# A transformer block in float32: the bias band written once, the clears spread, the last two batches sent to all experts

## The edit

Three things. The band is written once; the shifted copies come from reading it along its diagonals, which gives each row's copy in reversed order of partitions, so the constants that are multiplied with it are reversed too, and GpSimd's fills stand behind the first norm. Each clear has to wait for a turn_max of a later group. Batches 14 and 15 aren't sorted: every expert is applied to all 512 tokens, each product is scaled by the token's weight for that expert (0 for six of the eight), and GpSimd adds it up. The start times of sets 3 to 6 differ as well.

```diff
+WHOLE = (5, 6)
+WHOLE_BATCHES = [SETS[k][0] for k in WHOLE]
+TILES = [EXPERTS if k in WHOLE else 2 * T // TILE * len(batches) + EXPERTS - 1 for k, batches in enumerate(SETS)]
...
+def whole_steps(k, first, dt):
+    out = [(first + dt * (n - WBUF + 1.7) if n >= WBUF else first - 0.15, ("fetch_w", k, n)) for n in range(EXPERTS)]
+    for n in range(EXPERTS):
+        out += [(first + dt * (n + 0.4 * half), ("wide", k, n, half)) for half in range(HALVES)]
+        out += [(first + dt * (n + 1.3), ("narrow", k, n))]
+    return out
...
-             (26.9, 0.1, (31.1, 31.3, 31.5)), (30.4, 0.055, (32.1, 32.2)), (31.8, 0.03, (32.5,)), (32.7, 0.02, (33.2,))]
+             (26.9, 0.1, (30.8, 31.0, 31.2)), (30.2, 0.045, (31.535, 31.685)), (31.45, 0.07, ()), (32.4, 0.05, ())]
...
-    steps.insert(steps.index(("load", 0)) + 1, ("band",))
+    at = steps.index(("load", 0)) + 1
+    steps[at:at] = [("table",), ("band",), ("band_read",)]
+    steps.insert(steps.index(("norm", 0, 0)) + 1, ("fills",))
...
+    elif kind == "clear":
+        k = 4 + 10 * a[1] // CLEARS + 12 * a[0]
+        out += [(("turn_max", *ATTENTIONS[k // GROUPS], k % GROUPS), "sp"), (("fills",), "pool")]
...
-        band_bounce = scratch("band_bounce", [P, H, BAND], F32)
+        band_bounce = scratch("band_bounce", [H, BAND], F32)
...
-                    sp.dma_start(band_bounce.rearrange("r h m -> h r m"),
-                                 band.unsqueeze(1).broadcast_to([H, P, BAND])).then_inc(band_written, 16)
+                    sp.dma_start(band_bounce, band).then_inc(band_written, 16)
+
+                def band_back(s):
+                    def along(first, n, heads, step, width):
+                        return bass.AP(tensor=band_bounce.tensor, offset=band_bounce.offset + first, ap=[[1, n], [step, heads], [1, width]])
                     sp.wait_ge(band_written, 16)
-                    sp.dma_start(bias_whole, bass.AP(tensor=band_bounce.tensor, offset=band_bounce.offset + P - 1,
-                                                     ap=[[H * BAND - 1, P], [BAND, H], [1, NEAR]])).then_inc(band_read, 16)
+                    sp.dma_start(bias_whole, along(0, P, H, BAND, NEAR)).then_inc(band_read, 16)
...
                 def fetch_w(s, k, n):
...
+                    if k in WHOLE:
+                        sp.dma_start(wbuf[:, i % WBUF, :], din["expert_weights"][n, :, :]).then_inc(w_in[i % WBUF], 16)
+                        return
...
-                            ins = transpose(slot[:, 0, NEAR * i + P * half:NEAR * i + P * half + P],
-                                            bias_whole[:, h + i, P * (1 - half):P * (2 - half)], eye[:, :])
+                            ins = mm(slot[:, 0, NEAR * i + P * half:NEAR * i + P * half + P],
+                                     bias_whole[:, h + i, P * (1 - half):P * (2 - half)], eye_turned, start=True, stop=True)
...
             @block.tensor
...
+                def wide(s, slot, k, n, half):
+                    i = TILE_AT[k, n]
+                    pe.wait_ge(w_in[i % WBUF], 16 * (i // WBUF + 1))
+                    pe.wait_ge(hT_ready, turn["to_channels", SETS[k][0], 2])
+                    for j in range(2):
+                        col = HID * j + P * half
+                        ins = mm(slot[:, j, :], wbuf[:, i % WBUF, col:col + P], hT[2][:, :], start=True, stop=True)
+                    ins.then_inc(wide_up, 1)
+
+                def narrow(s, slot, k, n):
+                    i = TILE_AT[k, n]
+                    pe.wait_ge(wide_done, turn["wide", k, n, HALVES - 1])
+                    for t in range(NT):
+                        for j in range(HALVES):
+                            col = 2 * HID + C * j
+                            ins = mm(slot[:, 0, P * t:P * t + P], wide_hidden[:, n % 2, j, P * t:P * t + P], wbuf[:, i % WBUF, col:col + C],
+                                     start=(j == 0), stop=(j == HALVES - 1))
+                    ins.then_inc(narrow_done, 1)
...
             @block.scalar
...
+                def wide(s, slot, k, n, half):
+                    act.wait_ge(wide_up, turn[s])
+                    if turn[s] == 1:
+                        act.wait_ge(maxed[0], heads(B - 1, GROUPS - 1, PIECES - 1))
...
+                    nc.scalar.activation(wide_gated[:, turn[s] % 2, :], slot[:, 0, :], ACT.Tanh, scale=0.5).then_inc(wide_tanh, 1)
+
+                def narrow(s, slot, k, n):
...
+                    for t in range(NT):
+                        ins = nc.scalar.activation(weighed[turn[s] % 2][:, t, :], slot[:, 0, P * t:P * t + P], ACT.Copy,
+                                                   scale=weights[:, t, n:n + 1])
...
             @block.gpsimd
...
+                def fills(s):
+                    nc.gpsimd.memset(y_tiles[:, 0, :, :], 0.0).then_inc(tiles_cleared, 1)
...
+                def narrow(s, k, n):
+                    i = WHOLE.index(k)
+                    pool.wait_ge(narrow_weighed, turn[s])
+                    step(nc.gpsimd.tensor_tensor(total[i], u2[:, :, :] if n == 0 else total[i], weighed[turn[s] % 2], ALU.add))
...
             @block.vector
...
+                def wide(s, k, n, half):
...
+                    nc.vector.scalar_tensor_tensor(both, both, 1.0, slot[:, 0, :], ALU.add, ALU.mult).then_inc(wide_gated_ready, 1)
...
+                    nc.vector.tensor_tensor(wide_hidden[:, n % 2, half, :], both, slot[:, 1, :], ALU.mult).then_inc(wide_done, 1)
```

More of the change, by code:

```diff
@@ L78 @@
 END = len(ATTENTIONS)
-TILES = [2 * T // TILE * len(batches) + EXPERTS - 1 for batches in SETS]
+WHOLE = (5, 6)
+WHOLE_BATCHES = [SETS[k][0] for k in WHOLE]
+TILES = [EXPERTS if k in WHOLE else 2 * T // TILE * len(batches) + EXPERTS - 1 for k, batches in enumerate(SETS)]
+SORTED_TILES = sum(n for k, n in enumerate(TILES) if k not in WHOLE)
 TILE_AT = {t: i for i, t in enumerate((k, n) for k in range(len(SETS)) for n in range(TILES[k]))}
 TILE_LIST = list(TILE_AT)
-CHUNK_AT = {c: i for i, c in enumerate((k, c) for k in range(len(SETS)) for c in range(-(-TILES[k] // CHUNK)))}
+CHUNK_AT = {c: i for i, c in enumerate((k, c) for k in range(len(SETS)) if k not in WHOLE for c in range(-(-TILES[k] // CHUNK)))}
 CHUNK_LIST = list(CHUNK_AT)
@@ L193, in batch_steps @@
                       + [(s0 - 0.99, ("stack_in", b, 0)), (s0 - 0.9, ("project_v", b, 0))])
-    back = output_steps(b, 0) + [("stats", b, 1), ("norm", b, 1), ("spill", b, 0), ("stats", b, 2), ("norm", b, 3)]
+    back = (output_steps(b, 0) + [("stats", b, 1), ("norm", b, 1)] + [("spill", b, 0)] * (b < B - 1)
+            + [("stats", b, 2), ("norm", b, 3)])
     if near(b):
@@ L208, in batch_steps @@
     last = b == SETS[k][-1]
-    chains.append(spread(output_steps(b, 1), s1 + 0.02 * (b == B - 1), s1 + 0.2) + spread(mix, s1 + mix_at, s1 + sort_at - 0.02)
+    chains.append(spread(output_steps(b, 1), s1 + 0.02 * (b == B - 1), s1 + 0.2))
+    if k in WHOLE:
+        chains.append(spread([m for m in mix if m is None or m[0] not in ("rank", "place", "spill")], s1 + mix_at, s1 + sort_at))
+        chains.append(whole_steps(k, tiles_at, dt))
+        end = tiles_at + dt * (EXPERTS + 0.5)
+        if b < B - 1:
+            chains.append([(end - 0.15, ("recall_x1", b))])
+        chains.append([(end + 0.01 * i, s) for i, s in enumerate((("stats", b, 5), ("norm", b, 5), ("store", b)))])
+        return [s for chain in chains for s in at_breaks(chain)]
+    chains.append(spread(mix, s1 + mix_at, s1 + sort_at - 0.02)
                   + ([(s1 + sort_at - 0.01, ("plan", k))] if last else [])
-                  + spread([("scatter", b, i) for i in range(2 * NT)], s1 + sort_at, s1 + sort_at + (0.5 if b < 14 else 0.2)))
+                  + spread([("scatter", b, i) for i in range(2 * NT)], s1 + sort_at, s1 + sort_at + 0.5))
     if last:
@@ L299, in parts_of @@
         "down": [("pe", 0.65, 0), ("act", 0.28, 0)],
+        "wide": [("pe", 0.95, 0), ("act", 0.65, 0), ("dve", 1.35, 0)],
+        "narrow": [("pe", 1.0, 0), ("act", 1.2, 0), ("pool", 1.2, 0)],
+        "recall_x1": [("sp", 0.5, 3.5)],
         "fetch_w": [("sp", 0.6, 3.6)],
@@ L303, in parts_of @@
         "load": [("sp", 0.5, 4.5)],
-        "band": [("sp", 50.0, 12.0)],
+        "table": [("sp", 1.4, 2.5), ("dve", 0.2, 0)],
+        "band": [("pe", 1.5, 0), ("dve", 0.55, 0), ("sp", 0.4, 2.5)],
+        "band_read": [("sp", 3.2, 10.0)],
+        "fills": [("pool", 9.5, 0)],
         "stack_in": [("sp", 1.8, 10.5)],
@@ L347, in needs @@
         out += [(("split", b, l, i, 2), "sp") for i in range(2)]
-        if older:
-            out.append((("exp", *older, GROUPS - 1, PIECES - 1), "pe"))
+        out.append((("exp", *older, GROUPS - 1, PIECES - 1), "pe") if older else (("fills",), "pool"))
     elif kind == "turn_max":
@@ L362, in needs @@
     elif kind == "fetch_w":
-        out.append((("plan", b), "dve"))
+        if b not in WHOLE:
+            out.append((("plan", b), "dve"))
         old = TILE_AT[a] - WBUF
         if old >= 0:
```

(136 more changed lines are left out.)

71 lines of the change are left out of this document (47 added, 24 removed).

## What the kernel has to compute

```python
# first attention: bias depends on i - j alone
bias = rel_bias_table[bucket].transpose(2, 0, 1)
att = (einsum('bhid,bhjd->bhij', q, k) + bias[None]) * (1.0 / sqrt(D))
att = softmax(where(causal, att, -inf))
x = x + _layernorm(attention_out)
...
# second block: attention, then experts
x = x + attention(layernorm(x))
h = layernorm(x).reshape(b * t, d)
topk_scores, topk_idx = top_k(h @ gate_w, 2)
topk_probs = softmax(topk_scores)
weight = sum(one_hot(topk_idx, 8) * topk_probs[..., None], axis=1)
hid = silu(einsum('td,edh->eth', h, w1)) * einsum('td,edh->eth', h, w2)
out = einsum('etd,te->td', einsum('eth,ehd->etd', hid, w3), weight)
```

## Where the time went without the edit

| what | value |
|---|---|
| time, median of 3 | 2237.05 us (2236.91 to 2243.55) |
| the profiled execution, its own time | 2241.83 us |
| its span | 2240.0 us |
| PE busy over the span | 1712.1 us (76%) |
| DVE, ACT, POOL busy | 1409.5, 1053.5, 1046.8 us |
| PE busy in 0 to 120 us | 30.71 us |
| PE busy in 2000 to 2050, 2050 to 2080 us | 40.64, 19.10 us |
| PE busy in 2080 to 2140, 2140 to 2180, 2180 to 2240 us | 31.51, 2.18, 24.35 us |
| granted clock, 80 to 100 and 100 to 120 us | 0.59, 0.50 |
| DMA share, 0 to 30, 30 to 60, 60 to 80, 80 to 100, 100 to 120 us | 0.84, 0.91, 0.85, 1.11, 1.10 |

### Its profile

How to read it: one execution, slowest core, us unless ns; L and a number is a source line. 1 busy time by engine, 2 the same in 40 slices (tenths; PEclk the granted TensorE clock), 3 DMA queues, 4 the chain that set the end, 5 groups by cost and what they waited for, 6 DMA issues and landing times. The chain is left out here.

```text
span 2240.0 us, 61021 instructions
## 1 busy us (share of the span) xinstructions
PE 1712.1 (76%) x22737; PEld 1086.8 (49%) x22737; DVE 1409.5 (63%) x4745; ACT 1053.5 (47%) x1721; POOL 1046.8 (47%) x1469
## 2 busy tenths in 40 slices
PE   1368687978877988878798978889877968868513
PEld 0135354544454655545454645555554736545413
DVE  1654777777657666856767685767667666547322
ACT  0136355564545555535455554545545544535201
POOL 3405435363615353453646464463626453556532
PEclk9579799998989989989899999989998989989757
DMA  8942433533254445455544535455544545374433
GB/s 157 244 116 56 108 74 63 108 79 90 80 124 109 102 103 121 100 121 125 124 115 114 122 101 142 101 130 122 120 115 117 147 119 129 105 199 134 149 101 108
DMA packets 215621, 262.90 MB, mean 117 GB/s; under 512 B 29544, under 2 KB 173833, under 8 KB 209185
## 3 DMA queue, kind: packets, MB, share of 16 engines
q1 hardware_dynamic: 203500, 240.25, 44.6%
q0 software_dynamic: 8192, 16.79, 2.7%
q10 hardware_dynamic: 3636, 1.96, 0.3%
HBM read 157.93 MB, written 98.63 MB: 115 GB/s over the span
## 5 line engine op out<-in xcount | busy, mean ns | idle before, releaser
L1393 ACT ACTIVATE probs<-banks 128x1024 f32<-128x1024 f32 (+2 forms) x768 | 664.0, 880 | 475.2 <-PE banks L1181 270.4
L1667 DVE TENSOR_REDUCE top<-banks 128x2 f32<-128x768 f32 (+3 forms) x384 | 393.0, 1042 | 159.0 <-PE banks L1149 156.1
L1143 PE MATMUL banks<-k_stack,q_stack 60*128 60x384 bf16 (+3 forms) x2048 | 295.3, 320 | 126.7 <-DMA q_stack<-q_bounce 59.9
L1204 PE MATMUL single<-probs,v_aug 128*32 128x512 f32 (+3 forms) x4096 | 387.8, 468 | 5.0 <-ACT probs L1393 4.3
L1170 PE MATMUL banks<-q_stack,k_stack 63*128 63x512 bf16 (+3 forms) x2048 | 309.8, 313 | 74.4 <-ACT probs L1393 23.5
L1536 POOL CAST m_parts<-top 128x16 bf16<-128x16 f32 x128 | 32.9, 257 | 577.5 <-DVE top L1667 319.8
L1260 PE MATMUL banks<-hT_tile,wbuf 128*128 128x128 f32 x1416 | 214.4, 300 | 31.6 <-issue 21.2
L1684 DVE CUSTOM_DVE_ANT_0 near_sum<-banks,bias_qk,far_max 128x256 f32<-128x256 f32 x512 | 227.6, 482 | 9.1
L1553 POOL DMA_INDIRECT h_sorted<-normed,rows_u x128 | 131.4, 1027 | 198.0 <-DMA h_sorted<-normed,rows_u 131.2
L1260 PEld LDWEIGHTS banks<-hT_tile,wbuf 128*128 128x128 f32 x1416 | 186.5, 206 | 59.8 <-issue 39.2
L1673 DVE TENSOR_REDUCE far_max<-banks 128x2 f32<-128x256 f32 (+1 forms) x256 | 141.6, 553 | 108.5 <-PE banks L1143 107.8
(11 more groups left out here) (157 smaller groups left out, 2960.2 us busy)
## 6 DMA issues: line engine op xcount, KB each, us to landing
wbuf<-in_expert_weights SPq DMA_DIRECT2D x177, 384.0 KB
k_stack<-k_bounce SPq DMA_DIRECT2D x64, 384.0 KB, 7.9
q_stack<-q_bounce SPq DMA_DIRECT2D x64, 384.0 KB, 9.3
k_bounce<-k_parts SPq DMA_DIRECT2D x64, 192.0 KB
q_bounce<-q_parts SPq DMA_DIRECT2D x64, 192.0 KB
h_sorted<-y_tiles SPq DMA_DIRECT2D x48, 256.0 KB, 3.8
h_tiles<-h_sorted SPq DMA_DIRECT2D x177, 64.0 KB
y_sorted<-y_tiles SPq DMA_DIRECT2D x39, 256.0 KB, 4.1
```

What stands on the lines that cost most here:

```text
L1143: ins = mm(slot[:, e, keys * pr:keys * (pr + 1)], q_stack[p][rows(e, FIXED), pair, P * tile:P * tile + P], k_stack[p][rows(e, FIXED), pair ...
L1204: ins = mm(single[32 * j:32 * j + 2 * VCOL, P * kt:T], v_flat[WHEN[b, l] % 2][:, at:at + 2 * VCOL], probs[:, prob_index(b, l, g, kt) % PBU ...
L1393: nc.scalar.activation(dst, src, ACT.Exp, scale=SCALE).then_inc(exp_done, 1)
L1667: nc.vector.tensor_reduce(dst, scores, AX_X, ALU.max).then_inc(maxed[1], 1)
```

## Timing with the edit

Faster: a run takes 4.0% less time than it did.

The changed kernel takes 2149.57 us (median; 2144.8 to 2159.39) against 2240.3 us (the median of the kernel before with a fourth execution): a ratio of 0.960, 95% interval 0.955 to 0.965, so 90 us less. Its profiled execution has a span of 2152.5 us.

What follows compares the result with a forecast made beforehand. Bounds: at the start waits for the 128-fold band write and the clears, at the end sorting behind older gathers on GpSimd. 2237 us less 47 (start) and 70 (end) gives 2120 us, range 2092 to 2152 us.

Steps and rivals of the forecast that it cites:

- 47 us less from the start: Start of the kernel: band written once and clears held back, less what is given back, about 47 us gained.
- 70 us less from the end: End of the kernel: dense experts need no scatter, plan or gather; span ends at 2166 us, some 70 us gained.
- 25 to 30 us from the band: Start: written once instead of 128-fold, the band is back some 25 to 30 us sooner, and the projections move with it.
- 25 us from the clears: Start: clears held back in SyncE's queue free about 25 us more before the first exponential.
- 8 us given back later: After the start: maxima compete with the first exponentials and clears run beside attention, costing 8 us.
- The last attention, forecast 26 us longer: Last attention: part of batch 14's 41 us of dense products does not fit idle time, pushing it from 2072.16 to about 2098 us.
- about 20 us of idle TensorE: Window 2000 to 2073 us: TensorE idles about 20 us, where part of batch 14's 41 us fits.
- Behind the last attention, forecast 68 us: Tail: 10 us norm and turning, 41 us experts, 17 us clock, stalls and last norm and store.
- The price of an expert: Dense experts on TensorE: six amounts of 512 columns at 0.86 us each, 5.2 us per expert, 83 us for 16.
- Sorting behind gathers on GpSimd: End: last batch's expert tiles start only at 2176.86 us, after sorting behind older gathers on GpSimd.
- a way to a slower kernel: Dense products at half clock after attention, 164 us from 2083 us, and clears eating the start's gain: 2259 us; slower 0.02.

Runs made afterwards that it cites:

- run 29: Not a label, from "In that run 29 clears": changed kernel without the waits that hold the clears back; 2179.52 us, ratio 0.974.

## Looking back

### Why the forecast came near as a sum, and which step of it missed

The kernel went from 2240 to 2150 us because two waits left the path: some 48 us at the start, in which attention waited for the band's 128-fold write and for the clears, and 61 us at the end, in which TensorE waited for tokens to be scattered, read back and gathered. What follows the last attention shrank by 90 us (168 to 78), but batch 14's dense experts made that attention itself 43 us longer, since they take TensorE's time where it had little to spare. 2120 us was forecast, 47 us less from the start and 70 us less from the end; changed alone, the start brought 39 us (32 to 46) and the end 41 us (36 to 47), together 90 us (80 to 100). The causes were named rightly, but most sizes were forecast too favourably: the measured 2149.57 us lies 2 us below the upper end of the forecast range, 2092 to 2152 us, and it is the width of that range that held it.

- **The start, forecast 47 us.** That was 25 to 30 us from the band and 25 us from the clears, less 8 us given back later, so the first exponential should have come 50 to 55 us earlier. It moved from 127.86 to 80.33 us, 47.5 us, less than that; that the 47 turns up again there is chance. With only the start changed the whole kernel took 2200 us instead of 2240, 39 us less (32 to 46). The two causes were named rightly and shared out a little wrongly. The read of the band is issued 29.7 us earlier and the first activation comes 26.7 us earlier, as forecast. But with the band written once and the clears not held back the first exponential came at 108.99 us: the band alone is worth 19 us there, not 25 to 30. In that run 29 clears took SyncE's queue for 27.75 us ahead of the first stack transfers; they had moved up into the time that the band freed. Holding them back brings another 28.7 us there and 30 us in the whole (2179.5 against 2149.6 us), not 25.
- **How one slow write reached ScalarE too.** While the kernel before wrote the band (7.42 to 41.65 us), ScalarE needed 2.8 to 4.4 us for each of eight issues of a load, and so came to its first activation, which turns the first batch for the projections, only at 42.84 us. Its timeline there:

```profile
8.14 0.36 ACTq L1286 DMA_DIRECT2D small<-const_small  x1
8.53 4.36 ACTq L1286 DMA_DIRECT2D wq<-in_qk_weights  x1
...
37.78 2.77 ACTq L1286 DMA_DIRECT2D ln_cols<-in_L_ffn_ln_shift  x1
40.58 0.46 ACTq L1286 DMA_DIRECT2D bo_row<-in_L_ffn_bo  x1
```

In the changed kernel the same eight issues take 0.45 to 0.7 us and that activation stands at 16.18 us. With the new end and the old start, so with the 128-fold write, they took 2.45 to 4.34 us and the activation stood at 42.44 us. The Trainium skill, DMA: Bandwidth & Descriptors, section "Issuing engines are not separate DMA queues", says that transfers of all issuing engines run on the same 16 DMA engines and interleave. The trace agrees in that SyncE's write held up ScalarE's loads, and it shows further that the issuing itself became up to ten times slower (4.36 against 0.45 us).
- **What the start gives back, forecast 8 us.** With the start alone changed, the lead over the kernel before is 51 us at the first attention, 40 us after the sixth, 65 us at the twenty-fifth and 46 us at the last. So 5 us were given back by then, by the profiled executions; by the medians 39 us were left. What makes it rise and fall within that is not settled; as it does so without the dense experts too, it is not theirs.
- **The last attention, forecast 26 us longer; the step that failed.** It became 43 us longer (41 to 85 us). The forecast counted about 20 us of idle TensorE in 2000 to 2073 us and let some 15 of batch 14's 41 us of dense products fit there. The windows give 13.5 us (24.32 us busy in 31, 35.13 us busy in 42), and half of it lies ahead of the last attention, out of their reach: their input exists only once the attention before has ended and been normalized, and the first of them starts at 2011.30 us, 22 us into the last attention. In that attention itself TensorE was busy 35 of 42 us, and now is busy 73 of 85: of the 45.6 us of dense products 38 came on top. With batch 14 sorted again and only batch 15 dense the last attention took 50 us, which shows that batch 14's dense work is the cause of 35 of the 43 us; what the other 9 or so are stays open. Another 5 us or so went ahead of that attention, with the old start as with the new; their cause stays open too, and the new times of sets 3 to 6 were not tried alone.
- **Behind the last attention, forecast 68 us.** It took 78 us: 12 until the first dense product where 10 were forecast, 46 for eight experts where 41 were, and 20 behind them where 17 were, with the clock and stalls among these 17. The price of an expert was right, 5.2 us forecast, 5.22 measured. Most of what the experts took beyond eight times 5.22 us is the clock at their start: in 2075 to 2097 us the granted clock was 0.62 in the mean, nearer to 1.2 than to 2.4 GHz, after TensorE had been idle for 6.73 us, and the first two experts' wide products took 9.75 us; with batch 14's sorted tiles ahead of them, in a stretch with a granted clock of 1.00, the same products took 7.11 us. The 20 us behind the last product are its scaling on ScalarE, GpSimd's last sum, the last norm with the sum behind it, and the store, issued at 2142.02 us.
- **Sorting behind gathers on GpSimd.** This was named as what the tail waits for, and it is: with only batch 15 dense, TensorE idled 24.33 us for batch 14's tiles, and the kernel took 2167 us, about 18 us more than with both dense (ratios 0.966, 0.964 to 0.969, and 0.960, 0.955 to 0.965; the intervals touch, but every execution of the one is slower than every one of the other). In the kernel before, the last scatter of 128 rows took 2.23 us as a transfer, and GpSimd waited for each scatter before the next. Two of batch 15's in its timeline, L1553, behind a gather, L1563:

```profile
2147.76 0.97 POOL L1563 DMA_INDIRECT y_rows<-y_sorted,rows_y  x1 [0.30 <-issue]
2151.89 1.13 POOL L1553 DMA_INDIRECT h_sorted<-normed,rows_u  x1 [3.17 <-DMA h_sorted<-normed,rows_u]
2155.07 0.99 POOL L1553 DMA_INDIRECT h_sorted<-normed,rows_u  x1 [2.05 <-DMA h_sorted<-normed,rows_u]
```

The Trainium skill, DMA: Bandwidth & Descriptors, section "Anatomy of one DMA — SWDGE (gpsimd) path", puts the fixed cost of a transfer that GpSimd issues at about 2 us; the trace agrees. The eight scatters of batch 15, with gathers and a norm of older batches among them, took from 2136.31 to 2170.65 us.

The forecast named a way to a slower kernel: the dense products at half clock throughout, and the start's gain eaten up by the clears. Neither came: of the 16 experts only two, the first of batch 15, started at a lower clock (9.75 us where 7.11 were needed), and 39 us of the start remained.

### What to carry to other kernels

A transfer that nobody needs soon still costs what stands behind it in its queue: issue it after the small transfers on which the first computation waits (holding back 48 clears of 256 KB brought 30 us here). Where the last batches of a sorted stage run with nothing to hide behind, compute them densely if the extra TensorE time is below the wait for sorting: here the 8 dense experts of the last batch but one cost 35 us inside the last attention and took 45 us off what follows. And count idle time of an engine as room only from the moment at which the input of the moved work exists.

### What the runs showed that was not expected

While a transfer that writes 128 copies of 1.5 KB rows for 16 heads was under way, another engine's issues of small loads took 2.8 to 4.4 us instead of 0.45 us, eight in a row; it was seen in no other stretch of the start. With the band written once and the clears not held back, those issues took 0.45 to 0.67 us and the first activation stood at 16.20 us; with the 128-fold write put back behind the new end they took 2.45 to 4.34 us again. No clear was issued before 74.47 us in the kernel before. So it was that write which delayed an engine that does nothing with its data.
